# Attention and routing steps of the second token group placed at other chunks of the expert stage

**Profile.** One profiled execution on the slowest core, in us unless ns is written; L12 is line 12 of the kernel. 1 busy time (PEld: TensorE's weight loads), 2 busy tenths in 40 slices (PEclk: granted clock), 3 DMA queues, 4 the chain that ended last, 5 costly groups with the idle time before them and its releaser, 6 DMA issues.

```text
span 133.5 us, 3244 instructions; the slowest of 8 cores (133.2 to 133.7 us)
## 1 busy us (share of the span) xinstructions
PE 121.8 (91%) x1041; PEld 98.2 (74%) x1044; DVE 104.3 (78%) x355; ACT 82.6 (62%) x206; POOL 72.5 (54%) x91
## 2 busy tenths in 40 slices
PE   6986999999899799977999999959999999999992
PEld 2364777787677477743676998859798999999981
DVE  1488999999899863488777798989788968887572
ACT  3044599998857796674864655446464386667730
POOL 8505777989434669922470066226654156566740
PEclk9999999999999999999999999999999999999999
DMA  3647899500008089500000000000000010000001
GB/s 109 172 93 242 242 223 283 217 0 2 5 0 231 6 222 242 165 2 0 5 0 0 0 0 5 2 2 0 0 5 0 0 39 5 2 5 0 0 2 39
DMA packets 5074, 8.57 MB, mean 64 GB/s; under 512 B 671, under 2 KB 2848, under 8 KB 5058
## 3 DMA queue, kind: packets, MB, share of 16 engines
q1 hardware_dynamic: 4834, 8.16, 21.7%
q0 software_dynamic: 80, 0.14, 0.8%
q10 hardware_dynamic: 144, 0.07, 0.2%
HBM read 8.25 MB, written 0.26 MB: 64 GB/s over the span
## 4 chain that ended last, share of the span: by engine, by line
PE 74%; DVE 14%; ACT 6%; issue 3%; DVEq 0%; ACTq 0%
PE bank L1765 12%; PE bank L307 7%; PE bank L309 7%; PE bank L308 7%; PE bank L1426 6%; PE bank L1591 5%; PE bank L1437 4%; PE bank L1448 4%; ACT a_p L746 2%; ACT a_p L743 1%; PE bank L1736 1%; PE bank L1574 1%; PE bank L1562 1%; PE bank L1617 1%; PE bank L1499 1%
## 5 line engine op out<-in xcount | busy, mean ns | idle before, releaser
L858 ACT ACTIVATE si<-bank 128x256 f32<-128x256 f32 x48 | 18.5, 384 | 16.5 <-PE bank L309 15.3
L1200 DVE TENSOR_TENSOR gated<-bank,si 128x256 f32<-128x256 f32 x48 | 20.1, 419 | 6.5 <-ACT si L858 6.3
L642 POOL TENSOR_TENSOR agl<-gated,agh 128x256 f16<-128x256 f32 x22 | 14.8, 671 | 12.0 <-ACT agh L868 11.8
L627 POOL TENSOR_TENSOR a_p<-a_p 77x512 f16<-77x512 f32 x13 | 14.8, 1154 | 2.3 <-ACT a_p L746 1.8
L1765 PE MATMUL bank<-l_w,gated 128*128 128x128 f32 x104 | 15.8, 276 | 0.1
L1765 PEld LDWEIGHTS bank<-l_w,gated 128*128 128x128 f32 x104 | 13.6, 191 | 0.6 <-DVE x L1226 0.3
L307 PE MATMUL bank<-xh,w1l 128*128 128x256 f16 x48 | 13.1, 273 | 0.0
L309 PE MATMUL bank<-xh,w1h 128*128 128x256 f16 x48 | 13.1, 273 | 0.0
L309 PE MATMUL bank<-xh,w2h 128*128 128x256 f16 x48 | 13.1, 273 | 0.0
L308 PE MATMUL bank<-xl,w1h 128*128 128x256 f16 x48 | 13.1, 273 | 0.0
L307 PE MATMUL bank<-xh,w2l 128*128 128x256 f16 x48 | 13.1, 273 | 0.0
(11 more groups left out here) (237 smaller groups left out, 342.8 us busy)
## 6 DMA issues: line engine op xcount, KB each, us to landing
ring<-in_w SPq DMA_DIRECT2D x8, 384.0 KB, 11.2
l_w<-in_w SPq DMA_DIRECT2D x4, 384.0 KB, 7.5
wf<-in_wf SPq DMA_DIRECT2D x1, 526.5 KB, 4.8
ring<-in_ws SPq DMA_DIRECT2D x2, 256.0 KB, 7.7
we<-in_ws SPq DMA_DIRECT2D x1, 512.0 KB, 10.3
a_wa<-in_wa SPq DMA_DIRECT2D x3, 128.0 KB, 4.4
wl<-in_wl SPq DMA_DIRECT2D x1, 265.0 KB, 5.1
x<-in_x SPq DMA_DIRECT2D x1, 256.0 KB, 3.2
```

The source lines that it names most:

```text
L627: nc.gpsimd.tensor_tensor(p2[:, u % 4, :], p32[:, u % 2, :], p1[:, u % 4, :], ALU.subtract)\
L642: nc.gpsimd.tensor_tensor(agl[:, n % HALVES, :], ag[:, n % SLOTS, :], agh[:, n % HALVES, :], ALU.subtract).then_inc(ag_low.sem, 1)
L858: nc.scalar.activation(si[:, n % 2, :], bank_h1[n % 2][:, 0:GT], ACT.Silu).then_inc(si_ready.sem, 1)
L1200: nc.vector.tensor_tensor(out, bank_h2[n % 2][:, 0:GT], si[:, n % 2, :], ALU.mult)\
```

**Timings so far.**

- time, median of 3: 136.41 us (136.2 to 136.55)
- the profiled execution's own time: 136.37 us
- span of its slowest core: 133.7 us (cores 133.2 to 133.7)
- PE busy: 122.0 us, 91%
- DVE (VectorE) busy: 104.3 us, 78%
- ACT (ScalarE) busy: 82.6 us, 62%
- POOL (GpSimd) busy: 72.6 us, 54%
- 76 to 82 us: PE 5.97, DVE 5.86 of 6
- 82 to 90 us: PE 6.62, DVE 7.08 of 8
- 90 to 96 us: PE 5.97, DVE 5.25 of 6
- 96 to 102 us: PE 6.00, DVE 5.11 of 6
- 114 to 128 us: PE 14.00, DVE 9.75 of 14
- granted clock of PE in all these: 1.00

**Task.**

```python
x = x + jnp.tanh(g_xattn[0]) * _L0_xattn_ref(_layernorm(x), ctx, ...)
x = x + jnp.tanh(g_ffn[0]) * _L0_ffn_ref(_layernorm(x), ...)      # 8 experts, top 2
x = x + jnp.tanh(g_xattn[1]) * _L1_xattn_ref(_layernorm(x), ctx, ctx, ...)
x = x + jnp.tanh(g_ffn[1]) * _L1_ffn_ref(x, ...)

def _L1_xattn_ref(q, k, v, ...):      # one head of 128
    scores = (q @ Wq.T + bq) @ (k @ Wk.T + bk).T / sqrt(128)
    return softmax(scores) @ (v @ Wv.T + bv)

def _L1_ffn_ref(x, ...):              # 8 experts of 341 columns, top 4, and a shared one
    gate = x @ Wg.T + routing_bias
    weights = softmax(where(in top 4, gate, -inf))
    out = swiglu(x, Ws1, Ws2, Ws3)
    return out + sum_e weights[e] * swiglu(x, W1[e], W2[e], W3[e])
```

**Change tried.** The numbers of the chunks at which the steps of group 1 are done. On VectorE the second inversion moves from ahead of product 10 to behind it; unfolding, totals, residual, norm, rows, low part and logits move by one or two chunks. On TensorE the turn of the exponential and the attention product move by two chunks, the turn and logits of the norm by one. ScalarE's copies move with them. The shift and the halving (`a_shift` at 8, `a_halve` and the first inversion at 9), the router steps (22 to 25) and all that is in a step stay as they were.

```diff
@@ scalar
-                    if n == 11:
+                    if n == 13:
                         a_turned(1)
-                    if n == 17:
+                    if n == 18:
                         b_high(1)
@@ vector
                     for k in range(len(SUMS)):
                         if sum_end(k) - 1 in due(n - 1, DOWN_LAG):
                             add_sum(k)
-                    if n == 10:
-                        a_invert(1)
-
                     router_steps = router1.plan[slice(*ROUTER_STEPS.get(n, (0, 0)))]
                     for k in router_steps[:1]:
                         router1.vector_step(nc, dve, 1, k)
...
                         a_halve()
                         a_invert(0)
                     if n == 10:
+                        a_invert(1)
+                    if n == 11:
                         a_unfold()
-                    if n == 11:
+                    if n == 12:
                         a_totals(1)
-                    if n == 12:
+                    if n == 14:
                         a_residual(1)
-                    if n == 13:
+                    if n == 15:
                         b_norm_(1)
-                    if n == 16:
+                    if n == 17:
                         b_rows(1)
-                    if n == 18:
+                    if n == 19:
                         b_low(1)
-                    if n == 19:
+                    if n == 20:
                         b_logits(1)
```

**Predicted.** The prediction took VectorE to bound the kernel around the change, TensorE elsewhere in the expert stage. Removing 1.38 us of stall and adding 0.55 us gave a 0.8 us gain: 135.6 us from 136.41, range 134.95 to 136.3.

**After the run.** The edit hardly moved the run time (-0.29%).

| | before | changed |
|---|---|---|
| time, median of 15 runs each | 136.27 us (135.92 to 136.55) | 135.77 us (135.49 to 136.67) |
| ratio, 95% interval | | 0.9971 (0.9958 to 0.9985) |
| the profiled execution's own time | 136.37 us | 136.12 us |
| spans of the cores | 133.2 to 133.7 us | 132.4 to 133.2 us |
| 82 to 90 us | PE 6.62, DVE 7.08 of 8 | PE 6.70, DVE 7.37 of 8 |

The account below looks back on a forecast made before the run.

Parts of the forecast that it names:

- The stall of 1.38 us at the turn goes: TensorE's turn of the exponential: unfolding ends at 88.5, TensorE arrives at 88.96, so the 1.38 us idle time goes.
- A new stall comes at the down product of chunk 10, for the add into x: TensorE, bank 4: its first down product, at 88.5, waits about 0.55 us for VectorE's add, now behind the unfolding.
- Its size, 0.55 us: TensorE's wait at bank 4: VectorE's add follows the unfolding, from 88.5 to 89.1, costing about 0.55 us.
- The sum, 0.8 us: Whole kernel: 1.38 us of stall removed less 0.55 us of new stall, a gain of 0.8 us.
- Norm, rows, turn and logits bring no new stall: Chunks 15 to 20: these steps nearly keep their distances, so no stall of over 0.1 us is expected from them.
- The 0.40 us that VectorE had free at chunk 22 is enough: VectorE at 102.16: logits and comparisons, about 0.9 us, move from chunk 19 to 20 and use up its free 0.40 us.
- The forecast way to a slower kernel: VectorE falls behind; TensorE waits for gates and chunk 26's routing weights, some 1.2 us, time 136.8 us; chance of slower 0.08.

**Why the kernel became only 0.4 us faster, and where the prediction held.**

The main cause first: moving the exponential's steps exchanged a stall of TensorE of 1.38 us for one of 1.30 us. The turn of the exponential no longer waits, but the down product just ahead of it in TensorE's order, the first of a new sum in bank 4, now waits for the add of the last sum in that bank. That add stands on VectorE behind the unfolding (three instructions, a TENSOR_SCALAR and two squarings), and the unfolding itself doubled, from 0.85 to 1.68 us, because GpSimd's subtractions of w3 (they make the low part of these weights) now run beside it. With those subtractions held back until after the unfolding, and nothing else altered, it took 0.86 us. The 0.4 us that the kernel gained comes from the late part of the change, the norm and logits: with that part alone, and the old stall untouched, the kernel took 135.98 us, ratio 0.9970 (0.9959 to 0.9981), beside 0.9971 for all of it. (The early part without the late one was not run.)

- **The stall of 1.38 us at the turn goes.** The turn no longer waits: it starts at 90.42 us and the unfolding ended at 89.21. Part of this is the new stall's doing. Without it TensorE would have come to the turn at about 88.86 us (an estimate: the last up product starts at 88.30, 0.11 us later the down product could, and that takes 0.45 us of the pace), and the lengthened unfolding was not done by then; the forecast had 88.5 for its end and 88.96 for the turn. With the new stall taken away and the unfolding at its old length, the weight load of the turn waited 0.2 us.
- **A new stall comes at the down product of chunk 10, for the add into x.** Right in place and cause. With GpSimd's subtractions kept off the unfolding and the add put ahead of it, the down product did not wait and the kernel took 134.55 us (ratio 0.9869).
- **Its size, 0.55 us.** This is the step that failed: the stall measured 1.30 us. The term took the unfolding at 0.85 us, its duration in the old place, and didn't ask what other engines would be doing at the new time. (A small slip beside it: the add is written as 0.50 us and used as 0.6, from 88.5 to 89.1; it took 0.60.) The copy of the turned exponential on ScalarE moved from step 11 to 13; this let the casts of w3 behind it run 2.7 us earlier, and with them GpSimd's subtractions (from 89.53 to 86.83 us). With one wait that put them behind the totals (the sums over the unfolded exponential), the unfolding took 0.86 us, the stall was 0.47 us, close to the forecast term, and the kernel took 135.10 us (ratio 0.9909): 1.38 - 0.47 = 0.91 us of stall and the 0.42 us of the late part add up to 1.33 us, and 1.28 us were measured. The same collision made in the kernel before stretched the unfolding there to 1.98 us and the stall to 2.49.
- **The sum, 0.8 us.** About twice the measured 0.4 us. The forecast took a stall of 1.38 us away and put one of 0.55 us in; the measured terms are 1.38 - 1.30 = 0.08 us, and 0.42 us from a place that the sum left out. The forecast of 135.6 us came near 135.77 by luck: a loss of 0.75 us that was missed (1.30 for 0.55) and a gain of 0.42 us that was missed stood against each other.
- **Norm, rows, turn and logits bring no new stall.** Right, but they were taken as neutral, and they were the gain. On TensorE the turn of the rows took 0.47 us before and takes 0.22, the first gate product and the matmul behind it 0.39 and now 0.22. On VectorE the rows (two instructions) took 1.17 us before and 0.95 after. GpSimd's subtractions run beside them both times (93.24 to 95.8 us before, 95.22 to 100.4 after), and only how long each instruction takes differs: 0.54 and 0.71 us before, 0.34 and 0.70 after. And the add of a sum that the first gate product waits for came behind the rows, at 95.81 us, and now comes ahead of them, at 94.69. The trace shows both; how much each is worth alone was not tried.
- **The 0.40 us that VectorE had free at chunk 22 is enough.** Right: TensorE's lead of 0.46 us was kept up to the turn of the routing weights at chunk 26, and nothing waited on the way. The forecast way to a slower kernel didn't come about.

Which of VectorE's instructions are held up can be read from the rows. Beside GpSimd's subtractions the unfolding's TENSOR_SCALAR took 0.70 us for 0.23, and its squaring, whose two inputs lie in SBUF, 0.68 us for 0.33. The reciprocal that started at 86.71, 0.12 us ahead of the first subtraction, took 0.63 us, as it does without one, and the product that reads a bank and one SBUF tile took 0.36 us both times. In the Trainium skill, SBUF — State Buffer, "Who interferes with whom", VectorE and GpSimd share a pair of ports, which whoever comes first holds for the whole instruction: a `tensor_tensor` with both inputs in SBUF contends with GpSimd's reads, a `tensor_scalar` in a two-port mode contends with GpSimd, and an instruction with at most one SBUF input outside those modes doesn't. The trace agrees as far as it goes: the squaring and the TENSOR_SCALAR became longer, the product did not, and the second squaring, which starts after GpSimd's last subtraction has ended (at 88.76), took 0.32 us again. Which mode the TENSOR_SCALAR ran in no run here shows.

**What to carry to other kernels.**

When a step is moved, follow what stands behind it in each engine's order, since it moves too: here a copy taken out of ScalarE's way let GpSimd start early and doubled the time of VectorE's unfolding on the critical path (0.85 to 1.68 us). When the engine that ends a stall has no gaps, asking for the result later need not remove the stall: look for what else that engine owes, here an add for a bank. What brought the time down here was to keep GpSimd off the unfolding (the stall fell from 1.30 to 0.47 us) and then to order VectorE's work by deadline, the add first and then the unfolding (no stall, 134.55 us). And a duration read from a trace holds for its place in time: before it goes into a sum, look at what the engine that may block it does in the new place.

**What the runs showed of the hardware.**

A TENSOR_SCALAR of 0.23 us and a squaring of 0.33 us on SBUF tiles took 0.65 to 0.70 us each on VectorE while GpSimd ran a chain of subtractions of 0.67 us. This was measured three ways, for the unfolding's three instructions together: in the changed kernel (1.68 us), with GpSimd's work moved away (0.86 us), and with it put onto them in the kernel before (1.98 us). It does not hold for each instruction that overlaps a subtraction: of the two that make the norm's rows in the changed kernel, one took 0.34 us and one 0.70.

A stall can cost more than its length. In that last kernel TensorE was idle for 2.49 us on every core; on core 3 the granted clock then was 0.50 from 90 to 92 us and the core ended at 136.2 us, on core 1 it stayed at 1.00 and the core ended at 134.4. In the profiled execution three of the eight cores fell like core 3. With stalls of 1.30 us (changed) and 1.38 us (before) the granted clock from 88 to 94 us stayed at 1.00 on all eight cores. In the Trainium skill, TensorE: Matmul & The Clock Gate, "What's actually happening", idle time takes TensorE back to the slower clock. The trace agrees on the three cores that fell; on the other five the same stall of 2.49 us did not do it.
